# Where the attention steps stand among projections, routing and expert slots of one fused layer on eight cores

**Profiler page.** How to read it: one execution, slowest core, us unless ns; L and a number is a source line. 1 busy time by engine, 2 the same in 40 slices (tenths; PEclk the granted TensorE clock), 3 DMA queues, 4 the chain that set the end, 5 groups by cost and what they waited for, 6 DMA issues and landing times.

```text
span 2351.6 us, 31422 instructions; the slowest of 8 cores (2296.6 to 2351.6 us)
## 1 busy us (share of the span) xinstructions
PE 1569.5 (67%) x10932; PEld 866.0 (37%) x11034; DVE 1362.2 (58%) x1620; ACT 1113.5 (47%) x1766; POOL 413.9 (18%) x389
## 2 busy tenths in 40 slices
PE   0766767406676465556477889713999994699787
PEld 0333333104333232323234555302556652356222
DVE  1477777756898866858765768575232100000698
ACT  1233433216777565646555768644455531133344
POOL 0000000062102001101104345132111231122100
PEclk9888887757888776777788999856999997799877
DMA  9422221447999999999999873796788899811672
GB/s 163 114 81 73 77 71 54 90 80 186 223 231 231 210 241 232 221 232 235 215 270 276 261 263 85 238 310 216 274 303 318 291 302 268 283 48 39 189 239 81
DMA packets 118493, 459.44 MB, mean 195 GB/s; under 512 B 21842, under 2 KB 36787, under 8 KB 84420
## 3 DMA queue, kind: packets, MB, share of 16 engines
q0 software_dynamic: 52720, 250.79, 43.5%
q1 hardware_dynamic: 65620, 206.64, 28.0%
HBM read 434.21 MB, written 140.59 MB: 244 GB/s over the span
## 4 chain that ended last, share of the span: by engine, by line
PE 30%; DVE 21%; DMA 20%; SPq 13%; issue 10%; ACT 4%; another core or an unknown queue 1%; DVEq 1%; POOL 0%; ACTq 0%; POOLq 0%
PE pb L757 12%; DMA kv<-qkv 9%; PE pb L741 8%; DVE sS L1010 6%; PE pb L696 5%; SPq L491 5%; SPq L488 4%; DVE sW L1035 3%; DMA xg<-xnd,tokx 2%; DMA y<-ystg 2%; DMA base<-bse 2%; ACT sE L1147 2%; DVE sS L1007 1%; PE pb L724 1%
## 5 line engine op out<-in xcount | busy, mean ns | idle before, releaser
L1010 DVE TENSOR_TENSOR sS<-q,kv 128x2048 f32<-128x2048 bf16 (+5 forms) x352 | 553.5, 1606 | 252.8 <-ACT sE L1147 232.9
L1147 ACT ACTIVATE sE<-sS,kv 128x768 bf16<-128x768 f32 (+1 forms) x832 | 638.8, 844 | 121.4 <-DVE sS L1010 121.4
L757 PE MATMUL pb<-w2s,hT 128*128 128x512 bf16 x1852 | 450.3, 396 | 87.2 <-DMA w2s<-w 57.9
L741 PE MATMUL pb<-xTs,w1s 128*128 128x256 bf16 x3840 | 486.1, 288 | 33.1 <-ACT hT L1161 24.3
L741 PEld LDWEIGHTS pb<-xTs,w1s 128*128 128x128 bf16 x3840 | 384.8, 103 | 141.6 <-issue 80.2
L724 PE MATMUL pb<-sE,cbf_s 128*32 128x512 bf16 (+7 forms) x1536 | 144.2, 373 | 340.4 <-DVE sW L1035 334.5
L1035 DVE TENSOR_TENSOR sW<-sE,kv 128x2048 bf16<-128x2048 bf16 (+5 forms) x352 | 297.5, 879 | 27.1 <-issue 16.8
L757 PEld LDWEIGHTS pb<-w2s,hT 128*128 128x128 bf16 x1920 | 186.8, 101 | 316.5 <-issue 134.1
L1170 ACT ACTIVATE ystg<-pb 128x512 f32<-128x512 f32 x120 | 71.6, 597 | 394.0 <-PE pb L761 361.7
L696 PE MATMUL pb<-wqkvs,xTb 128*128 128x512 bf16 x742 | 205.2, 434 | 46.9 <-DVE qst L876 37.9
L724 PEld LDWEIGHTS pb<-sE,cbf_s 128*32 128x32 bf16 x1536 | 48.6, 104 | 422.6 <-issue 414.3
(11 more groups left out here) (135 smaller groups left out, 1376.0 us busy)
## 6 DMA issues: line engine op xcount, KB each, us to landing
w1s<-w POOLq DMA_DIRECT2D x32, 1024.0 KB, 23.2
w2s<-w POOLq DMA_DIRECT2D x32, 1024.0 KB
w1b<-w1s SPq DMA_DIRECT2D x32, 1024.0 KB, 53.4
w2b<-w2s SPq DMA_DIRECT2D x32, 1024.0 KB, 29.3
w1s<-w1b POOLq DMA_DIRECT2D x32, 1024.0 KB, 11.2
w2s<-w2b POOLq DMA_DIRECT2D x32, 1024.0 KB
y<-ystg SPq DMA_DIRECT2D x60, 512.0 KB
q<-qkv SPq DMA_DIRECT2D x64, 256.0 KB
```

The lines of the kernel that those rows point to most:

```text
L741: mm = pe.matmul(pb[b][:][:, i * SL:(i + 1) * SL], w1s[:, hch // 4, c0:c0 + 128], xTs[:, g % 2, dc, :], start=dc == 0, stop=dc == DCH - 1)
L757: mm = pe.matmul(pb[b][:][:, 0:512], hT[:, hch, th * 128:(th + 1) * 128], w2s[:, hch // 4, c0:c0 + 512], start=hch == 0, stop=False)
L1010: op = ve.tensor_tensor(o, q, k, Alu.mult)
L1147: ex = ac.activation(sE[:, c % 3, j, 0:n], sS[:, c % 2, j, 0:n], Act.Exp, bias=kv4[:, T % 2, j, 512:514].bitcast(F32))
```

**Old kernel.**

| | before |
|---|---|
| time, median of 3 runs | 2381.43 us (2380.27 to 2400.81) |
| the profiled execution's own time | 2353.14 us |
| its span, slowest core | 2351.6 us |
| TensorE matmul busy | 1569.5 us (67%) |
| VectorE busy | 1362.2 us (58%) |
| ScalarE busy | 1113.5 us (47%) |
| GpSimd busy | 413.9 us (18%) |
| chain of waits that ended last | PE 30%, DVE 21%, DMA 20%, SyncE's queue 13%, issue 10% |

**Computes.**

```python
B, S, D = (2, 8192, 1024)           # x; 16 heads of 64, 8 experts of 1024x2048
xn = _layernorm(x, axis=-1)
# attention: per token, 16 heads, 64x64 scores among the channels
Q = (xn @ Wq + bq).reshape(b, s, H, C) / 8
K = (xn @ Wk + bk).reshape(b, s, H, C)
V = (xn @ Wv + bv).reshape(b, s, H, C)
scores = jnp.einsum('bshq,bshk->bshqk', Q, K)       # causal mask over q, k
attn = jnp.einsum('bshqk,bshk->bshq', softmax(scores), V)
s = attn.reshape(b, s, HID) @ Wo + bo
# experts: top 2 of 8, one after the other
topk_vals, topk_idx = top_k(softmax(xn @ gate_W + gate_b), 2)
outs, boost = [], xn
for i in range(2):
    eo = relu(boost @ W1[e_i] + b1[e_i]) @ W2[e_i] + b2[e_i]   # e_i of the token
    outs.append(eo)
    boost = boost + 0.5 * eo
g = silu(layernorm(xn + sum(topk_vals[i] * outs[i]), gamma, beta))
return x + s * g
```

**Patch.** The two attention steps in each projection tile from the third on (28 in all) go away. Behind the routing stand 8 steps in place of 4, and each of the first eight slots of the first sweep has 16 in place of 14. The seven other slots of that sweep (6 each), the merge between the sweeps (8 in all) and the second sweep (2 a slot) have the same count a slot; what is left goes on in the second sweep, so that this has 25 steps in place of 17 and its last attention step is in its thirteenth slot in place of the ninth. "EPRE" and its loads move with it.

```diff
         for j in range(6):
             out.append(("QK", T, j))
-            if T >= 2 and j in (1, 4):
-                att(1)
         out.append(("QS", T))
...
     out.append(("TK", 1))
-    att(4)
+    att(8)
     out.append(("TX", 0))
...
-            steps = (14 if s < E else 6) if sw == 0 else 2
+            steps = (16 if s < E else 6) if sw == 0 else 2
```

**Forecast.** It took a TensorE-VectorE chain to bound the projections, DMA and the q, k, v load the first eight slots, TensorE the second sweep. -108 + 25 + 40 + 12 = -31 us gave 2350 us, range 2305 to 2405.

**After the run.** Change in run time: -3.5%.

The changed kernel takes 2284.89 us (median of 10 runs, 2274.82 to 2309.5) against 2371.97 us of the kernel before beside it (10 runs). The ratio is 0.9652, 95% interval 0.9609 to 0.9694: 3.5% or, by the ratio, some 83 us faster.

What follows compares the result with a forecast made beforehand.

Steps and rivals of the forecast that it cites:

- Projections, -108 us: Projections: fourteen tiles fall from 25.4 us to about 17.7 us without their attention steps, removing 108 us, 3.9 us a step.
- Routing, +25 us: Behind the routing: attention's first q, k, v load and five steps TensorE must finish before the first slot return 25 us.
- First eight slots, +40 us: First eight slots, DMA engines full: q, k and v loads come round more often, 5 us a slot, 40 us in all.
- strongest rival of the forecast: First eight slots: q, k, v reload sets them, 14 us more each, 110 us, about 2420 us; slower by over 1%: 0.26.
- Second sweep, +12 us: Second sweep, bound by TensorE: eight more steps at about 1.5 us each on that engine, 12 us.
- the same stall comes with them: Second sweep: loads for the end come later but bring the same stall; no separate size given.

**Why the direction was right and the time was not.**

The forecast was 2350 us (2305 to 2405), 31 us faster; the kernel came out at 2284.89 us, 83 us faster by the ratio and 20 us below the range. (Some 9 us of the distance are the kernel before itself, 2381 us where the forecast started and 2372 beside the changed kernel.) The direction was right, the size was not, and of the four terms of its sum only one held. The terms below are means of the eight cores in one profiled execution of each kernel.

**The main cause.** Two stretches make the kernel faster. An attention step among the projections cost about 3.9 us (109 / 28), because TensorE waited for VectorE behind the step's products: tiles of about 25 us became tiles of 17.6 us, and the projections end 109 us earlier, of which 58 us are left at the first expert slot. And the loads that the end needs moved, with the last attention step, from behind the ninth to behind the thirteenth slot of the second sweep, and the last slots there take 33 us less. Runs show both. With only the end loads moved to the later place, the kernel before became 1.45% faster (0.9855), and the stretch they stand in 22 us shorter. With the 28 projection steps put back, the end loads late, and 16 steps a slot as in the changed kernel (the second sweep then has none), it was 1.4% faster than before (0.9861), so the other steps that moved brought nothing in sum. Taking the 28 steps out of the projections, and so putting 25 into the second sweep, is the rest of the way: from 0.9861 to 0.9652, 2.1% or about 50 us.

**Projections, -108 us: right.** The forecast took the tile without a step as the model for all and said 108 us for the core that was slowest before. On that core 13 of the 14 tiles gave 102 us, 7.9 us each where 7.7 were forecast, and the last matmul of the projections starts 109 us earlier on the mean of the eight cores (112 on that core, of which 5 lie ahead of the tiles that changed).

**Routing, +25 us: right in kind, too small.** The forecast saw that attention's first load of q, k and v now stands behind the routing. It did not follow SyncE's list: the load comes behind the token list of the second sweep, is issued at 419.5 us, and VectorE idles for 73 us before it. 109 us gained in the projections and 58 left at the first slot make the term 51 us. With the two first loads issued among the projections the first slot starts 52 us earlier still and the ratio is 0.9389.

**First eight slots, +40 us: too large.** These slots kept the DMA share at 0.96 to 1.01 and grew by 23 us in all (657 to 680). The strongest rival of the forecast, that the reload of q, k and v keeps its 90 us for 13 steps and adds 110 us, was wrong for 16 steps a slot. It had named the right limit of the kernel before: there the reload and its issues were 61% of the chain of waits in these slots on one core and 47% on another. But with 16 steps a slot they were 21% and 40% of it, and VectorE's products of the attention rose from 13% to 41% and from 22% to 29%. With 18 steps a slot VectorE was busy for 663 of 729 us, the slots grew by 52 us more and the DMA share fell to 0.88.

**Second sweep, +12 us and "the same stall comes with them": the step that failed.** It was wrong twice. The forecast charged each of the eight additional steps its 1.5 us on TensorE in full, because in a stretch of that sweep TensorE is busy for 96 of 100 us. But these steps stand behind that stretch, in the tenth to thirteenth slot, where TensorE was busy for 163 of 225 us and waited for transfers. No cost of theirs can be seen: with the loads late and no step there this stretch took 196 us, in the changed kernel, with eight steps, 185. And the stall did not come with the loads: in the old place stores of results waited behind them in SyncE's queue and token gathers were late (28.9 and 27.4 us in one wait each), and three slots took 59, 45 and 51 us where undisturbed ones take 32 to 36. In the new place one slot takes 46 us. Together the term was -33 us, not +12, and that difference of 45 us is the largest of the miss. Moving these loads alone, with every step left in place, gave 22 of the 33 us; where the other 11 come from no run isolates. That the loads then meet fewer slots which still fetch weights and store results is the likely reason for the 22; the runs show the effect of the place, not whether the order in the queue or the crowded DMA engines caused it.

**Not in the sum.** The six slots between became 16 us shorter and the last slot of the first sweep with the merge 7 us longer, with unchanged counts of steps. In the three kernels with 16 steps in the eight slots ahead of them these six took 245 to 247 us, in the others 258 to 267. No run tells why. With both, the terms -109 + 51 + 23 - 16 + 7 + 0 - 33 + 2 make -75 us, the change of the mean span (the last three are the first nine slots, the next five and the end).

**What to carry to other kernels.**

When filler work is moved among stages, price it where it lands in each engine's list, not by the average of the sweep it lands in: a step cost 3.9 us in one stage, 1.4 us in another (23 us over 16 steps, and 3.3 us each for the 16 after them) and nothing in a third. Then look for what else moves with the last or the first piece: here the loads tied to the last attention step and the load tied to the first one were worth about 34 us (19 to 49) and some 60 us. A load that is needed right behind a chain of dependent steps should be issued ahead of that chain, and a burst of loads in a queue that also carries stores should stand where few stores are left to delay.

**What the runs showed of the hardware.**

The same 11.5 MB of end loads (2 x 8 tiles of 0.5 MB, 2 MB of output weights, 1.5 MB of norm parameters and attention results) cost a time that depended on the core: in one profiled execution of each kernel, moving them gave cores 0 to 3 between 29 and 50 us in that stretch and cores 4 to 7 from a loss of 9 us to a gain of 18. Single executions of one kernel also differ in which cores are the slowest, so how much of this belongs to the core is open. The other surprise was how little the eight full slots lost: with a DMA share already at 0.99, 16 more steps (73.8 us more VectorE work) made them 2 us longer on one core and 23 us on the mean of the eight.
